# Attention on two fp32r row tiles, in a fixed two-step order of maximum and score units

## The edit

q and k are kept as two fp32r parts, whose three cross products give 52 rows with ALiBi and 54 with the maximum. So a head fits in 64 rows, and the heads of a group lie on the two row halves of the array, two slots in each. A maximum unit now covers one half and one bank of PSUM (four banks in a ring); VectorE reduces the two banks of a pair of units, both halves, in one instruction. The plan becomes a fixed order over two steps, with maximum units between score products, so that the halves alternate. The causal mask of the scores is no longer added by TensorE; GpSimd writes zeros into the probabilities of diagonal steps. The mask of the maxima is added in two products of 64 rows. The copy of the feed-forward weights is issued by SyncE with two staging buffers instead of GpSimd with one, and the projection stores two float32 parts instead of three bf16 ones.

```diff
-Q_PART = (0, 0, 1, 0, 2, 1)
-K_PART = (0, 1, 0, 2, 0, 1)
+Q_PART = (0, 0, 1)
+K_PART = (0, 1, 0)
+HALF = 64
...
-                        nc.vector.tensor_sub(rest[:, m % 2], full[:, m % 2], parts[:, m, 0]).then_inc(step_done, 1)
-                        dve.wait_ge(step_done, 4 * MQK * i + 2 * n + 1)
-                        nc.vector.tensor_copy(parts[:, m, 1], rest[:, m % 2]).then_inc(step_done, 1)
-                        dve.wait_ge(step_done, 4 * MQK * i + 2 * n + 2)
-                        nc.vector.tensor_sub(parts[:, m, 2], rest[:, m % 2], parts[:, m, 1]).then_inc(parts_ready, 1)
+                        nc.vector.tensor_sub(parts[:, m, 1], full[:, m % 2], parts[:, m, 0].bitcast(F32)
+                                             ).then_inc(parts_ready, 1)
...
-    LEAD = 3
+    LEAD = 4
+    AHEAD = SUB * NT + LEAD
+    PLACES = ((1, 1, 2), (1, 2, 1))
...
-            for c in range(chunks[tb]):
+            for c in range(tb + 1):
                 for u in range(SUB):
-                    blocks = min(8, SUB * tb + u + 1 - 8 * c)
-                    heads = 4 if blocks <= 2 else 2 if blocks <= 4 else 1
-                    for j in range(0, 4, heads):
+                    blocks = SUB if c < tb else u + 1
+                    for slots in ((0, 1),) if blocks <= 2 else ((0,), (1,)):
                         if late and late[0][0] == len(ring):
-                            ring.append(("turn", late.pop(0)[1]))
-                        last = (c, u, j + heads) == (chunks[tb] - 1, SUB - 1, 4)
-                        ring.append(("unit", (g, tb, u, j, heads, c, blocks, last)))
-            late.append((len(ring) + 3, NT * g + tb))
-    ring.append(("turn", late.pop(0)[1]))
...
-    return steps, first_step, chunks, ring, ring_at
+                            ring += [("turn", late[0][1]), ("rest", late.pop(0)[1])]
+                        for half in range(2):
+                            last = (c, u, slots[-1], half) == (tb, SUB - 1, 1, 1)
+                            ring.append(("unit", (g, tb, u, slots, half, c, blocks, last)))
+            late.append((len(ring) + 4, NT * g + tb))
+    ring += [("turn", late[0][1]), ("rest", late.pop(0)[1])]
+    turn_at = {what: r for r, (kind, what) in enumerate(ring) if kind == "turn"}
+    def size(r):
+        kind, what = ring[r]
+        return len(what[3]) * what[6] if kind == "unit" else 0
+    ring_at, r, max_blocks, score_blocks = [], 0, 0, 0
+    for n, (g, tb, s) in enumerate(steps):
+        due = [turn_at[k] + 2 for k in range(G * NT) if first_step[k] - LEAD <= n]
+        ranges = [range(r, max([r] + due))]
+        score_blocks += 4 * min(SUB, SUB * (tb + 1) - s)
+        for count in PLACES[n % 2]:
+            max_blocks += sum(size(q) for q in ranges[-1])
+            start = r = ranges[-1].stop
+            target = score_blocks + 4 * SUB * AHEAD
+            ahead = max_blocks
+            while r < len(ring) and (count or ring[r][0] != "unit") and ahead + size(r) <= target:
+                count -= ring[r][0] == "unit"
+                ahead += size(r)
+                r += 1
+            ranges.append(range(start, r))
+        max_blocks += sum(size(q) for q in ranges[-1])
+        ring_at.append(ranges)
+    assert r == len(ring)
+    return steps, first_step, ring, ring_at
...
+    RINGS = 4
...
-        Qs = sb("Qs", [P, NT, 4, TB], BF16)
+        Qs = sb("Qs", [P, NT, 2, TB], F32R)
...
-        max_psum = ps("max_psum", [P, 2, 2 * TB], F32)
+        max_psum = ps("max_psum", [P, RINGS, TB], F32)
...
+                if kind == "rest":
+                    return
+                pe.wait_ge(ring_free, r // 2 + 1)
                 if kind == "turn":
                     pe.wait_ge(neg_ready, what + 1)
-                    nc.tensor.transpose(max_psum[0:32, r % 2, 0:P // 2].bitcast(BF16),
-                                        neg_parts[:, what % NT].rearrange("p c h u -> p (c h u)"), ident[:]
-                                        ).then_inc(ring_ready, 1)
+                    nc.tensor.transpose(max_psum[0:32, r % RINGS, 0:P],
+                                        neg_parts[:, what % NT].rearrange("p h a x -> p (h a x)").bitcast(F32), ident[:]
+                                        ).then_inc(ring_ready, 2)
                     return
-                g, tb, u, first, heads, c, blocks, _ = what
-                if (u, first, c) == (0, 0, 0):
+                g, tb, u, slots, half, c, blocks, _ = what
+                if (u, slots[0], half, c) == (0, 0, 0, 0):
                     pe.wait_ge(q_loaded[tb], Q_DMAS * DMA * (g + 1))
                     pe.wait_ge(k_loaded[g % 2][tb], K_DMAS * DMA * (g // 2 + 1))
-                for h in range(heads):
-                    q_block = Qs[0:QK_ROWS, tb, first + h, u * P:(u + 1) * P]
-                    for b in range(0, blocks, SUB):
-                        w = min(SUB, blocks - b) * P
-                        diag = 8 * c + b + w // P == SUB * tb + u + 1
-                        at = h * (8 // heads) * P + b * P
-                        mm = nc.tensor.matmul(max_psum[:, r % 2, at:at + w], q_block,
-                                              Ks[0:QK_ROWS, g % 2, (8 * c + b) // SUB, first + h, 0:w],
-                                              start=True, stop=not diag)
-                        if diag:
-                            mm = nc.tensor.matmul(max_psum[:, r % 2, at + w - P:at + w], ident[:], future[:],
-                                                  start=False, stop=True)
+                w, diag = blocks * P, c == tb
+                rows = slice(HALF * half, HALF * half + QK_ROWS)
+                all_rows = slice(HALF * half, HALF * (half + 1))
+                for n, slot in enumerate(slots):
+                    at = n * (TB // len(slots))
+                    mm = nc.tensor.matmul(max_psum[:, r % RINGS, at:at + w], Qs[rows, tb, slot, u * P:(u + 1) * P],
+                                          Ks[rows, g % 2, c, slot, 0:w], start=True, stop=not diag)
+                    for part in range(2 if diag else 0):
+                        mm = nc.tensor.matmul(max_psum[:, r % RINGS, at + w - P + HALF * part:at + w],
+                                              mask_rows[all_rows, part], mask_cols[all_rows, part, HALF * part:P],
+                                              start=False, stop=part == 1)
                 mm.then_inc(ring_ready, 1)
...
+            def score(n, j):
                 g, tb, s = steps[n]
                 skip = max(0, s - SUB * tb) * P
-                e = 4 * n + j
-                out = score_psum[:, e % SLOTS, 0:TB - skip]
-                diag = s >= SUB * tb
+                e, slot = 4 * n + j, j // 2
+                rows = slice(HALF * (j % 2), HALF * (j % 2) + ROWS)
                 pe.wait_ge(exp_done, e + 1)
-                mm = nc.tensor.matmul(out, Ks[0:ROWS, g % 2, s // SUB, j, (s % SUB) * P:(s % SUB + 1) * P],
-                                      Qs[0:ROWS, tb, j, skip:TB], start=True, stop=not diag)
-                if diag:
-                    mm = nc.tensor.matmul(out[:, 0:P], future[:], ident[:], start=False, stop=True)
-                mm.then_inc(scores_ready, 1)
+                nc.tensor.matmul(score_psum[:, e % SLOTS, 0:TB - skip],
+                                 Ks[rows, g % 2, s // SUB, slot, (s % SUB) * P:(s % SUB + 1) * P],
+                                 Qs[rows, tb, slot, skip:TB], start=True, stop=True).then_inc(scores_ready, 1)
             def weigh(n):
...
                     pe.wait_ge(acc_copied, NT * g + tb + 1)
                 if s == SUB * tb:
                     pe.wait_ge(v_loaded[tb], DMA * (g + 1))
-                pe.wait_ge(exp_done, 4 * n + 4 + SLOTS)
+                if s >= SUB * tb:
+                    pe.wait_ge(masked, SUB * (NT * g + tb) + s - SUB * tb + 1)
+                else:
+                    pe.wait_ge(exp_done, 4 * n + 4 + SLOTS)
                 for j in range(4):
                     mm = nc.tensor.matmul(y_psum[32 * j:32 * j + 32, skip:TB], Vs[:, s, j, :],
                                           probs[:, (4 * n + j) % PSLOTS, 0:TB - skip],
                                           start=s == 0, stop=s == SUB * (tb + 1) - 1)
                 mm.then_inc(pv_done, 1)
...
-            for r in ring_at[0]:
-                ring_entry(r)
             for n in range(NSTEP):
                 g, tb, s = steps[n]
-                for j in range(4):
-                    if s == 0 and j == 0:
-                        k = NT * g + tb
-                        pe.wait_ge(max_loaded[k % 4], 2 * DMA * (k // 4 + 1))
-                    score_tile(n, j)
-                    if j == 1 and n >= LAG:
+                due, first, second, third = ring_at[n]
+                maxima(due)
+                if s == 0:
+                    k = NT * g + tb
+                    pe.wait_ge(max_loaded[k % 4], 2 * DMA * (k // 4 + 1))
+                score(n, 0)
+                if n % 2 == 0:
```

(168 more changed lines are left out.)

76 lines of the change are left out of this document (38 added, 38 removed).

## What the kernel has to compute

```python
qkv = x @ W_attn + b_attn
q, k, v = ...
att = jnp.einsum('bhtd,bhsd->bhts', q, k) / jnp.sqrt(D)
att = att + alibi_causal_mask        # slope * (s - t), and -inf where s > t
att = jax.nn.softmax(att, axis=-1)
y = jnp.einsum('bhts,bhsd->bhtd', att, v)
x = layernorm(x + y @ W_proj + b_proj)
h = silu(lin(x, w1)) * lin(x, w2)
h = gelu(lin(h, h1)); h = gelu(lin(h, h2))
x = layernorm(x + lin(h, w3))
```

## Baseline

| | |
|---|---|
| time, median of 3 runs | 2518.13 us (2515.01 to 2521.3) |
| profiled execution, its own time | 2516.63 us |
| its span in the trace | 2514.6 us |
| mean granted TensorE clock | 0.987 of full speed |
| TensorE matmul busy | 2409.4 us (96%) |
| VectorE busy | 1708.1 us (68%) |
| ScalarE busy | 1480.2 us (59%) |
| GpSimd busy | 88.6 us (4%) |
| score products, first and last start | 126.7 us, 1785.4 us |
| DMA traffic | 123.41 MB |

### One profiled run, no edit

How to read it: one execution, slowest core, us unless ns; L and a number is a source line. 1 busy time by engine, 2 the same in 40 slices (tenths; PEclk the granted TensorE clock), 3 DMA queues, 4 the chain that set the end, 5 groups by cost and what they waited for, 6 DMA issues and landing times. The chain is left out here.

```text
span 2514.6 us, 36040 instructions
## 1 busy us (share of the span) xinstructions
PE 2409.4 (96%) x13794; PEld 1172.2 (47%) x13794; DVE 1708.1 (68%) x1975; ACT 1480.2 (59%) x2820; POOL 88.6 (4%) x145
## 2 busy tenths in 40 slices
PE   8799999999999999999999999998799999999998
PEld 5333333333333333333333333332488888888886
DVE  6688888887887877888878778782245436534532
ACT  4246666676777766777777667777533434433342
POOL 0000000000000000000000000000000000000000
PEclk9789999999999999999999999999999999999999
DMA  8870011004110012310010212000400001001000
GB/s 251 229 168 29 28 28 28 29 18 117 45 34 23 12 29 73 89 37 20 28 29 18 67 39 93 1 5 5 168 29 25 17 25 33 8 25 33 8 9 9
DMA packets 97959, 123.41 MB, mean 49 GB/s; under 512 B 12704, under 2 KB 75552, under 8 KB 97824
## 3 DMA queue, kind: packets, MB, share of 16 engines
q1 hardware_dynamic: 83680, 85.64, 12.3%
q0 software_dynamic: 9536, 27.53, 3.3%
q10 hardware_dynamic: 4608, 8.39, 0.9%
HBM read 76.17 MB, written 45.09 MB: 48 GB/s over the span
## 5 line engine op out<-in xcount | busy, mean ns | idle before, releaser
L483 ACT ACTIVATE probs<-score_psum 128x512 f32<-128x512 f32 (+3 forms) x2304 | 1150.2, 563 | 529.5 <-PE score_psum L422 312.5
L506 DVE TENSOR_REDUCE chunk_max<-max_psum 128x1 f32<-128x1024 f32 (+5 forms) x1120 | 1250.5, 1158 | 305.6 <-PE max_psum L406 191.6
L422 PE MATMUL score_psum<-Qs,Ks 102*128 102x512 bf16 (+3 forms) x2304 | 695.9, 363 | 8.8 <-ACT probs L483 8.0
L406 PE MATMUL max_psum<-Ks,Qs 100*128 100x512 bf16 (+3 forms) x2304 | 665.5, 369 | 37.6 <-DVE chunk_max L506 19.3
L438 PE MATMUL y_psum<-probs,Vs 128*32 128x512 f32 (+3 forms) x4608 | 573.6, 570 | 9.8 <-issue 8.3
L406 PEld LDWEIGHTS max_psum<-Ks,Qs 100*128 100x128 bf16 x2304 | 183.3, 98 | 492.4 <-DVE chunk_max L506 197.0
L422 PEld LDWEIGHTS score_psum<-Qs,Ks 102*128 102x128 bf16 x2304 | 216.6, 97 | 407.5 <-ACT probs L483 244.5
L787 PE MATMUL hid_psum<-hid_hi,w_late 128*128 128x512 f32 x1024 | 406.5, 397 | 0.0
L787 PE MATMUL hid_psum<-hid_lo,w_late 128*128 128x512 f32 x1024 | 404.5, 395 | 0.0
L935 DVE TENSOR_TENSOR hid_lo<-full_f,hid_hi 128x512 fp32r<-128x512 f32 x192 | 134.8, 702 | 270.9 <-ACT hid_hi L855 269.9
L853 ACT ACTIVATE full_f<-hid_psum,scales 128x512 f32<-128x512 f32 x128 | 88.2, 689 | 311.5 <-PE hid_psum L787 287.0
(11 more groups left out here) (68 smaller groups left out, 1120.7 us busy)
## 6 DMA issues: line engine op xcount, KB each, us to landing
parts_dram<-parts SPq DMA_DIRECT2D x32, 384.0 KB, 4.6
Qs<-parts_dram SPq DMA_DIRECT2D x192, 64.0 KB
Ks<-parts_dram SPq DMA_DIRECT2D x192, 64.0 KB, 3.2
w_stage<-ffn_w_dram POOLq DMA_DIRECT2D x22, 512.0 KB, 3.9
ffn_w_copy_dram<-w_stage POOLq DMA_DIRECT2D x22, 512.0 KB, 3.1
v_ones_dram<-v_ones SPq DMA_DIRECT2D x32, 256.0 KB, 5.0
Vs<-v_ones_dram SPq DMA_DIRECT2D x32, 256.0 KB, 5.5
yT_dram<-acc ACTq DMA_DIRECT2D x32, 256.0 KB, 2.3
```

Source lines behind the costliest of these rows:

```text
L406: mm = nc.tensor.matmul(max_psum[:, r % 2, at:at + w], q_block, Ks[0:QK_ROWS, g % 2, (8 * c + b) // SUB, first + h, 0:w], start=True, stop ...
L422: mm = nc.tensor.matmul(out, Ks[0:ROWS, g % 2, s // SUB, j, (s % SUB) * P:(s % SUB + 1) * P], Qs[0:ROWS, tb, j, skip:TB], start=True, stop ...
L483: nc.scalar.activation(probs[:, e % PSLOTS, 0:TB - skip], score_psum[:, e % SLOTS, 0:TB - skip], ACT.Exp).then_inc(exp_done, 1)
L506: nc.vector.reduce_max(chunk_max[:, tb, first:first + heads, u, c], max_psum[:, r % 2].rearrange("p (h k) -> p h k", h=heads)[:, :, 0:bloc ...
```

## Measured

The edit cost 7.1% of the run time.

The changed kernel takes 2696.15 us (2689.86 to 2700.74) against 2518.3 us before: a ratio of 1.0705, interval 1.0678 to 1.0731. It is 178 us slower, where 2,280 us were predicted.

What follows compares the result with a forecast made beforehand. The prediction took TensorE to bound the attention stage before and VectorE after: 1660 us falling to about 1,430 us, 230 us less, and 10 us less elsewhere, gave 2,280 us from 2518.3 us, range 2,160 to 2,410.

Steps and rivals of the forecast that it cites:

- The row halves overlap, and fp32r costs no rate: Attention stage: neighbouring products on alternating row halves can overlap; an fp32r matmul takes 0.214 us, as in the feed-forward stage.
- 0.9 us for the eight products of a step: Attention step on TensorE: with overlap, four score and four maximum products cost about 4 x 0.22 = 0.9 us.
- The rival on the slow side: Attention stage: without overlap TensorE stays at 2.8 us a step, waits add 0.1 us: about 2,560 us; chance of slower 0.07.
- About 2.0 us of TensorE work a step, then VectorE bounds with gaps of 5 to 10%: Attention stage: TensorE falls from 2.8 to about 2.0 us a step; VectorE's reductions then bound, with 5 to 10% gaps.
- 1,330 us foreseen: VectorE in the attention stage: about 1,090 reductions at 1.16 us, 1,260 us, with some 70 us of small work.
- those last steps, at ScalarE's 2.1 us: End of the attention stage: maxima end up to 36 steps before the end, which then run at ScalarE's 2.1 us.
- its 1,430 us: Forecast length of the whole attention stage, 230 us less than the 1660 us before.
- Projection and feed-forward hardly change, 10 us less: Outside attention: hardly any change; 10 us taken for fewer conversions and larger packets in the start.

## Review

### Why the prediction was wrong

**The main cause.** TensorE's products did become cheap, but the time they freed became a wait for VectorE. TensorE runs in program order, and it may not begin a pair of maximum products until VectorE has reduced the pair before the last one; in these waits it stood for 268 us (50 of them behind weight chunks that came late to VectorE), against 19 us before. At full clock a step off the diagonal still took 2.81 us in the mean (2.92 before). Two losses on top of this tied pace turn the small gain that is left into +178 us: the order of SyncE's queue, 73.6 us (2696.2 to 2622.6 us once only that was mended), and the clock.

That the loop through VectorE holds the pace, a further run shows: from the kernel with SyncE's queue mended, with the reduction cut to half of its columns outside the diagonal and nothing of TensorE's work changed, the time fell from 2622.6 to 2434.5 us, below the 2520 us of the kernel before. That is the step (2.85 to 2.57 us at full clock) and the clock (half-clock time 327 to 133 us) together. Whether more banks would do the same, no run shows.

Point by point:

- *The row halves overlap, and fp32r costs no rate.* Right. Score and maximum products on the two halves start together (both at 1200.00 us), and pairs follow each other at 0.24 us. But 0.9 us for the eight products of a step was too little: six of them ahead of a weighted sum took 1.03 us in the median (119 such groups at full clock), 0.34 us for the first pair and 0.42 us from the last pair to the sum. That makes about 1.3 us for eight and 2.3 us of TensorE work a step (an estimate from these times), not 2.0. The rival on the slow side, halves that don't overlap, did not happen; the kernel was slower for other reasons. The Trainium skill, in "TensorEngine Tiling (Array Packing)", Key Properties, says that different tiles can load weights and multiply in parallel; the trace agrees, with that pair.
- *About 2.0 us of TensorE work a step, then VectorE bounds with gaps of 5 to 10%.* This is the step that failed. VectorE's work was sized well (1,330 us foreseen; 1278 us between the first and the last score). But it fills 72% of that stretch of 1784 us: for every 100 us of work there are 40 us of gaps, not 5 to 10. Of these 506 us of gaps 211 lie in the steps at full clock, where it is still 21 for every 100 (off the diagonal 2.3 us of work in 2.8 us); 205 in the steps partly or wholly at half clock; and 89 in the last 36 steps, which have no maxima. The prediction named those last steps, at ScalarE's 2.1 us, but its 1,430 us is 1,330 us with gaps alone: 36 x 2.1 = 76 us were left out of the sum. I added up each engine's work and took the largest, where the time is that of a chain through the engines (with the reduction cut, VectorE's work fell by 0.91 us a step and the step by 0.28, so it isn't VectorE's load alone): weighted sum 1.07 us, the second half of a pair, a reduction of 1.2 us, free banks, scores, the next weighted sum. With two pairs of banks no more than one reduction can be ahead. Placing whole pairs on either side of the sum cut TensorE's wait for VectorE to 73 us, raised that for ScalarE from 4 to 90, and the kernel took 2744.0 us; the steps with maxima took as long as before that edit.
- The Trainium skill says in "TensorEngine Tiling (Array Packing)", PSUM Bottleneck, that tiling speeds up TensorE but not the clearing of PSUM, which after a fourfold speedup may become the bottleneck. The trace agrees: a reduction took 1.22 us before and after, and TensorE's wait for it grew by 248 us.
- *The clock was left out of the sum.* The granted clock was 0.99 of full speed in the scores' stretch and fell to 0.90: 352 us at 1.2 GHz, 23 before. Short waits stand ahead of nearly all falls: TensorE stood for 1.8 us in the mean of the 10 us before one. But it stood for 1.5 us in stretches of 10 us at full clock too, so the trace alone doesn't show that waits cause falls; the run with filler products, below, speaks for it. Ahead of the one at 1741.7 us TensorE waited 0.76 us for a reduction, and right after it 1.18 us ahead of the transposition of the maxima, for VectorE again:

```profile
1740.63 0.50 PE L430 MATMUL max_psum<-Ks,Qs 52*128 52x512 f32 x1 [0.76 <-DVE chunk_max L548]
...
1742.54 0.37 PE L417 MATMUL max_psum<-ident_f,neg_parts 128*32 128x128 f32 x1 [1.18 <-DVE chunk_max L548]
```

In a half-clock stretch TensorE can be left without slack (windows at half and at full clock; behind the length, TensorE's busy time):

```profile
963.50:970.30 6.80, 6.79 (x32) 2.46 (x32) 2.35 (x3) 2.36 (x5) 1.13 (x2) 0.50 0.02 5
```

```profile
1749.00:1759.00 10.00, 8.25 (x60) 3.27 (x62) 8.65 (x8) 7.59 (x15) 0.00 (x0) 1.00 0.00 0
```

  There the clock costs time directly. With SyncE's queue mended, 851 filler products in TensorE's idle places took the kernel from 2622.6 to 2592.6 us, and half-clock time from 327 to 213 us in the profiled executions, though that with filler was the slowest of its four (2613.4 us). As the steps at full clock got no shorter (2.88 against 2.85 us), these 30 us, net of the filler's own work, are put down to the clock. What the remaining 213 us cost was not measured alone; 27 steps wholly at half clock took 4.42 us in the mean with the queue mended, against 2.85 at full clock; taken over all 327 us that would make 327 x (1 - 2.85 / 4.42) = 116 us, a rough estimate, since the slow steps also hold longer waits. The Trainium skill, "TensorE: Matmul & The Clock Gate", under "A second HAM failure mode: psum-queue depth-cycling", describes small idle times between groups of matmuls that make the clock swing between its two levels; the trace agrees with the swing.
- *Projection and feed-forward hardly change, 10 us less.* Wrong in both. The loads for the feed-forward stage were behind the last score in SyncE's queue (a wait of 31.2 us; the stretch after the last score 761.4 us against 729.2, and 733.4 once mended). The first score starts 20.8 us later; the plan now puts the maxima of two query blocks ahead of it, and the first maximum itself starts at 118.8 us against 109.4. No run took this apart.
- *What was not looked at:* the weight copy moved from GpSimd's queue to SyncE's, behind 48 key loads at a group's end. VectorE waited 53.5 us for chunks, TensorE with it.

What stays open is how the 104 us that the queue doesn't explain divide; by the run with filler the clock has some 30 of them or more, the later start about 19, and the run with the shorter reduction lessened both the clock's falls and the step's length.

### What to carry to other kernels

When an engine that works in order is made faster, don't ask which engine has the most work next: walk the chain of one step through all engines, with the buffers' depth, and see which wait it now enters; here two pairs of banks, each 1.2 us of reduction, with a weighted sum of 1.07 us in between that nothing may interrupt, gave 2.8 us a step and not the 2.3 us of VectorE's work. In this kernel the waits also came with a lower clock on TensorE (352 us at 1.2 GHz against 23), so a saving there can cost twice. And a move of a few DMA issues to another queue needs its own look at what stands in front of them: here 48 loads, 23 us.

### What the runs showed of the hardware

- More matmuls made a kernel faster: with 851 overwritten products added ahead of known waits it took 2592.6 instead of 2622.6 us, with a granted clock over the span of 0.945 to 0.957 instead of 0.923 to 0.928. Doubling every maximum product instead cost 172 us (2696.2 to 2868.6).
- The clock also fell where TensorE's records show hardly a gap. In the changed kernel's last steps, without maxima, it was at half for 20.5 us, from 1854.3 us, though TensorE had been busy for 9.64 of the 10 us before, and at full soon after, with the same kind of work:

```profile
1854.30:1874.80 20.50, 19.98 (x69) 5.19 (x69) 0.00 (x0) 12.24 (x24) 0.00 (x0) 0.50 0.04 14
1880.00:1900.00 20.00, 19.20 (x99) 5.72 (x99) 0.00 (x0) 17.43 (x35) 0.00 (x0) 1.00 0.00 1
```

  No run explains it.
- A weight load of 54 rows in fp32r takes 186 ns (median) against 98 ns for 102 rows in bf16, and the longer load hardly shows in the pace: of three pairs of products in a row on alternating halves the third followed the second after 0.24 us, the second the first after 0.34 us (medians of 119 groups).
